# Graph network of four layers: one-hots moved from VectorE to ScalarE, products cut in four, a reduction written as additions of halves

### What does this kernel compute?

```python
# layer 1, twice (F = 64, then 32): 8 of 125 kernels per edge
z = einsum('ni,kio->nko', x, W)
msg = einsum('es,eso->eo', basis, z[col[:, None] * K + idx])     # s: 8
out = segment_sum(msg, row) / max(deg, 1)
# layer 2: 9 kernels per edge
messages = einsum('ek,ei,kio->eo', basis, x[row], weight)        # k: 9
out = zeros.at[col].add(messages)
# layer 3: 34 values of a node table per edge, no product
segment_sum(table[col], row)
```

### What was edited?

The one-hots of `local_phase` are made on ScalarE: a Square of (node number - source) per tile into a bf16 buffer, then one ReLU of 1 minus that for the group. The two products of a group in `spline_conv` become four of half the size. In `nine_kernels` the product becomes four of a quarter, and the reduction becomes additions of 4, 2, 1 kernels onto as many others, and the ninth kernel last.

```diff
 def local_phase(...):
+    square = carve(EP, [3, G, P], BF16)
...
-    @block.vector
-    def _(v):
-        with v.Fori(0, ROUNDS) as i:
+    @block.scalar
+    def _(a):
+        with a.Fori(0, ROUNDS) as i:
             for x in range(3):
                 g = 3 * i + x
-                v.wait_ge(s[f"scattered{x}"], i + 1)
-                v.tensor_tensor(local[:, x], bc(iota_n[:, None, :], [EP, G, P]),
-                                bc(srcl[:, bass.ds(g * G, G)][:, :, None], [EP, G, P]), ALU.is_equal).then_inc(s[f"onehot{x}"], 1)
-                if message:
+                a.wait_ge(s[f"scattered{x}"], i + 1)
+                for k in range(G):
+                    o = a.activation(square[:, x, k, :], iota_n[:, :], ACT.Square, bias=srcl[:, bass.ds(g * G + k, 1)], scale=-1.0)
+                o.then_inc(s["squared"], 1)
+                a.wait_ge(s["squared"], g + 1)
+                a.activation(local[:, x], square[:, x], ACT.Relu, bias=1.0, scale=-1.0).then_inc(s[f"onehot{x}"], 1)
+
+    if message:
+        @block.vector
+        def _(v):
+            with v.Fori(0, ROUNDS) as i:
+                for x in range(3):
+                    v.wait_ge(s[f"scattered{x}"], i + 1)
                     env["message"](v, env, x, i)
 def spline_conv(env):
...
             for d1 in range(2):
-                o = v.tensor_tensor(prod[:, :, 4 * d1:4 * d1 + 4], rows[:, x, :, line * d1:line * d1 + 4 * F]..., 
-                    bc(weights[:, :, 4 * d1:4 * d1 + 4, None], [EP, G, 4, F]), ALU.mult)
+                for few in (slice(0, G // 2), slice(G // 2, G)):
+                    o = v.tensor_tensor(prod[:, few, 4 * d1:4 * d1 + 4], rows[:, x, few, line * d1:line * d1 + 4 * F]...,
+                        bc(weights[:, few, 4 * d1:4 * d1 + 4, None], [EP, G // 2, 4, F]), ALU.mult)
 def nine_kernels(env):
...
-        v.tensor_tensor(prod, rows[:, x]..., bc(weights[:, :, None], [EP, G * 9, C]), ALU.mult).then_inc(s["products"], 1)
-        v.wait_ge(s["products"], g + 1)
-        v.tensor_reduce(msg[:, x], prod.rearrange("p (g k) f -> p g f k", k=9), AX.X, ALU.add).then_inc(s[f"message{x}"], 1)
+        for few in range(4):
+            here = slice(few * G * 9 // 4, (few + 1) * G * 9 // 4)
+            o = v.tensor_tensor(prod[:, here], rows[:, x, few * G // 4:(few + 1) * G // 4]...,
+                                bc(weights[:, here, None], [EP, G * 9 // 4, C]), ALU.mult)
+        o.then_inc(s["products"], 1)
+        v.wait_ge(s["products"], 4 * g + 1)
+        by_kernel = prod.rearrange("p (g k) f -> p g k f", k=9)
+        for n, half in enumerate((4, 2, 1)):
+            v.tensor_tensor(by_kernel[:, :, 0:half], by_kernel[:, :, 0:half], by_kernel[:, :, half:2 * half], ALU.add
+                            ).then_inc(s["products"], 1)
+            v.wait_ge(s["products"], 4 * g + n + 2)
+        v.tensor_tensor(msg[:, x], by_kernel[:, :, 0], by_kernel[:, :, 8], ALU.add).then_inc(s[f"message{x}"], 1)
```

More of the change, by code:

```diff
@@ L711, in _ @@
                         env["sp"](sp)
-        local_sems = {k: sem("local_" + k) for k in ["window", "products"] + [f"{k}{x}" for k in ("message", "onehot", "scattered")
+        local_sems = {k: sem("local_" + k) for k in ["window", "products", "squared"] + [f"{k}{x}" for k in ("message", "onehot", "scattered")
                                                                                for x in range(3)]}
@@ L999, in message @@
                 for d1 in range(2):
-                    o = v.tensor_tensor(prod[:, :, 4 * d1:4 * d1 + 4], rows[:, x, :, line * d1:line * d1 + 4 * F].rearrange(
-                        "p g (k f) -> p g k f", k=4), bc(weights[:, :, 4 * d1:4 * d1 + 4, None], [EP, G, 4, F]), ALU.mult)
+                    for few in (slice(0, G // 2), slice(G // 2, G)):
+                        o = v.tensor_tensor(prod[:, few, 4 * d1:4 * d1 + 4], rows[:, x, few, line * d1:line * d1 + 4 * F].rearrange(
+                            "p g (k f) -> p g k f", k=4), bc(weights[:, few, 4 * d1:4 * d1 + 4, None], [EP, G // 2, 4, F]), ALU.mult)
                 o.then_inc(s["products"], 1)
@@ L1525, in message @@
                 v.wait_ge(s[f"z{x}"], 16 * G * i + 16 * G)
-                v.tensor_tensor(prod, rows[:, x].rearrange("p g (k f) -> p (g k) f", k=9), bc(weights[:, :, None], [EP, G * 9, C]),
-                                ALU.mult).then_inc(s["products"], 1)
-                v.wait_ge(s["products"], g + 1)
-                v.tensor_reduce(msg[:, x], prod.rearrange("p (g k) f -> p g f k", k=9), AX.X, ALU.add).then_inc(s[f"message{x}"], 1)
+                for few in range(4):
+                    here = slice(few * G * 9 // 4, (few + 1) * G * 9 // 4)
+                    o = v.tensor_tensor(prod[:, here], rows[:, x, few * G // 4:(few + 1) * G // 4].rearrange("p g (k f) -> p (g k) f", k=9),
+                                        bc(weights[:, here, None], [EP, G * 9 // 4, C]), ALU.mult)
[7 more added lines that the diff above has]
+                v.tensor_tensor(msg[:, x], by_kernel[:, :, 0], by_kernel[:, :, 8], ALU.add).then_inc(s[f"message{x}"], 1)
             env["message"] = message
```

### Where does the old version spend its time?

One profiled execution on the slowest core, in us unless ns is written; L12 is line 12 of the kernel. 1 busy time (PEld: TensorE's weight loads), 2 busy tenths in 40 slices (PEclk: granted clock), 3 DMA queues, 4 the chain that ended last, 5 costly groups with the idle time before them and its releaser, 6 DMA issues. The chain is left out here.

```text
span 9878.1 us, 87195 instructions
## 1 busy us (share of the span) xinstructions
PE 4816.8 (49%) x22020; PEld 3051.5 (31%) x22027; DVE 6095.4 (62%) x9048; ACT 3117.8 (32%) x7643; POOL 5983.6 (61%) x5692
## 2 busy tenths in 40 slices
PE   6210064654333327777777749333335677743333
PEld 3210053543222223444444423222223333322222
DVE  6100196335989869999999964455547999941111
ACT  0840002331000006777777753000003666620000
POOL 3777500002777737777777730677765777757775
PEclk5555587776555557888888875555557999975555
DMA  1000001998777741111111118655552333320001
GB/s 32 4 4 4 20 0 27 294 293 255 224 222 223 223 116 20 20 20 20 20 20 20 20 9 279 181 162 160 161 140 83 99 99 98 99 32 14 14 14 12
DMA packets 340671, 927.96 MB, mean 94 GB/s; under 512 B 157224, under 2 KB 191296, under 8 KB 327829
## 3 DMA queue, kind: packets, MB, share of 16 engines
q0 software_dynamic: 260032, 608.93, 24.3%
q1 hardware_dynamic: 80552, 318.17, 10.4%
HBM read 641.94 MB, written 284.76 MB: 94 GB/s over the span
## 5 line engine op out<-in xcount | busy, mean ns | idle before, releaser
L742 POOL DMA_INDIRECT work<-z_tab,idxz x1632 | 1860.2, 1140 | 2016.0 <-ACTq L733 1519.3
L695 PE MATMUL ps<-work 128*128 128x391 bf16 x9792 | 1924.3, 358 | 909.1 <-ACT work L658 686.0
L768 PE MATMUL ps<-work 128*64 128x125 f32 (+2 forms) x4896 | 1104.8, 415 | 2340.0 <-DVE work L1007 1637.6
L768 PEld LDWEIGHTS ps<-work 128*64 128x64 f32 (+2 forms) x4896 | 860.0, 190 | 2586.0 <-issue 2502.5
L695 PEld LDWEIGHTS ps<-work 128*128 128x128 bf16 x9792 | 1003.8, 105 | 1836.8 <-ACT work L658 751.9
L658 ACT ACTIVATE work<-work 128x96 bf16<-128x96 bf16 x4488 | 1211.5, 360 | 118.0 <-DVE work L623 114.7
L593 POOL DMA_INDIRECT work<-zl_tab,idx x816 | 954.4, 1170 | 374.5 <-issue 263.1
L1000 DVE TENSOR_TENSOR work<-work,basis 128x1024 f32<-128x1024 f32 x612 | 724.4, 1225 | 647.2 <-DMA work<-z_tab,idxz 646.6
L593 POOL DMA_INDIRECT work<-h_tab,idx x816 | 776.6, 952 | 370.9 <-issue 248.4
L278 POOL DMA_INDIRECT rec_tab<-basis,idx x782 | 778.9, 996 | 351.1 <-issue 246.5
L742 POOL DMA_INDIRECT work<-y_tab,idx x816 | 798.2, 978 | 318.3 <-issue 248.4
(11 more groups left out here) (296 smaller groups left out, 6295.4 us busy)
## 6 DMA issues: line engine op xcount, KB each, us to landing
z_tab<-work SPq DMA_DIRECT2D x100, 1680.0 KB
z_tab<-work SPq DMA_DIRECT2D x100, 700.0 KB
work<-z_tab,idxz POOLq DMA_INDIRECT x1632, 4.0
work<-ew_tab SPq DMA_DIRECT2D x102, 256.0 KB
z_tab<-work SPq DMA_DIRECT2D x100, 195.0 KB
work<-h_tab,idx POOLq DMA_INDIRECT x816
work<-t_tab,idx POOLq DMA_INDIRECT x816
work<-zl_tab,idx POOLq DMA_INDIRECT x816, 2.8
```

Of the source, the lines that this page charges most:

```text
L695: mm = pe.matmul(ps[:, 2 * u + h, 0:HW], w, ohr[:, x, k, h * HW:(h + 1) * HW], start=False, stop=False, skip_group_check=True)
L742: gp.indirect_dma_start(rows[:, x, k, :], None, table, bass.IndirectOffsetOnAxis(ap=idx[:, g * G + k:g * G + k + 1], axis=0)).then_inc(s[f ...
L768: mm = pe.matmul(flat[0:F, bass.ds(to[k], P)], out_of(x, k), local[:, x, k, :], start=False, stop=False, skip_group_check=True)
```

### What were the times without the change?

| | |
|---|---|
| time, median of 3 | 9893.12 us (9891.65 to 9899.06) |
| the profiled execution | 9879.64 us, span 9878.1 us |
| busy: PE, DVE, ACT, POOL | 4816.8, 6095.4, 3117.8, 5983.6 us |
| gathers L742 from z_tab (e2, e3), x1632 | mean 1140 ns |
| gathers L742 from y_tab (e5), x816 | mean 978 ns |
| gathers L593 from zl_tab (e4), x816 | mean 1170 ns |
| one-hot L751, 128x500 (e2), 128x1000 (e3, e5) | mean 687 and 1203 ns |
| product L1000, 128x1024, two a group (e2, e3) | mean 1225 ns |
| additions L1005, 128x1024, 128x512; L1007, 128x256 | mean 1225, 692, 425 ns |
| product L1526, 128x2304 (e4) | mean 2558 ns |
| reduction L1529, 128x2304 to 128x256 (e4) | mean 4119 ns |

### What happened to the run time?

New time over old: 0.9687, so faster.

The median fell from 9893.97 us to 9586.33 us, a ratio of 0.9687 with an interval of 0.9671 to 0.9704: 3.1% faster, 307.6 us. The profiled executions have spans of 9878.1 and 9592.3 us, 285.8 us apart.

A forecast was written before the change was run, and what follows sets the result against it. The prediction took GpSimd's back-to-back gathers, some held by VectorE operations, to bound all four stages. Its terms, -25, -90, -100 and -70 us, summed to -285 us, giving 9605 us, range 9500 to 9720.

The forecast's parts named there:

- The hold sets the time, not VectorE's busy time: All four gather stages: gathers starting inside some VectorE operations are held; VectorE's saved time counts only where gathers run sooner.
- The stage of the last layer loses its only holder, 25 us: Last layer's gathers: they lose about 0.03 us each to their only holder, which goes; about -25 us.
- The second stage, 100 us: 64-feature messages: VectorE, with 5.1 us of work per group, becomes the limit at about 5.35 us; -100 us.
- The third stage, 90 us: 32-feature messages: comparison goes, products hold at most 0.65 us instead of 1.2; about 0.9 us per group, -90 us.
- strongest way to slower: Additions hold like products, nine-kernel stage loses 1 us more per group, shorter products catch as many gathers elsewhere; 9950 us.
- The nine-kernel stage, 70 us: Nine-kernel stage: product's hold falls from 1.7 us to two or three of 0.3 us, additions may hold; -70 us.
- The fear that additions would hold where the reduction did: Nine-kernel stage: the four two-operand additions, 2.8 us for 4.1 us of reduction, may hold gathers the reduction let pass.
- The sum: All four stages: terms of -25, -90, -100 and -70 us add up to -285 us.

### Why was the prediction right, and where it missed?

The main cause: GpSimd issues one gather after the other in all four stages that the change touches, and a gather that starts while VectorE runs certain operations is held until that operation is over. The change took those holds away or cut them. From the first to the last gather it saved 97 us in the second stage (messages of 64 features), 64 us in the third (32 features), 98 us in the nine-kernel stage and 28 us in the stage of the last layer, in all 287.5 us. The spans of the profiled executions differ by 285.8 us. All of it is in the gathers' own durations, which shrank by 287.2 us; the issue between them stayed the same. The forecast was 9605 us; the measured median is 9586.33 us, 307.6 us below that of the kernel before.

- **The hold sets the time, not VectorE's busy time: right.** With the nine-kernel sum alone turned into additions, VectorE had 16 us less to do in each 150 us of that stage and the time did not move (9884.46 against 9891.01 us). With the products alone cut, VectorE had more to do and the kernel took 9731.32 us. With multiplications of two operands put beside the last layer's gathers, the 34 that started 0.07 us or more into one took 2.15 to 3.31 us instead of 0.94; a longer reduction lengthened none of 115.

  The Trainium skill, page SBUF — State Buffer, section "Who interferes with whom", says that a VectorE instruction with two SBUF inputs contends with a GpSimd instruction that reads SBUF, and that a reduction on trn2 never does. The multiplication and the reduction above agree with both.

- **The stage of the last layer loses its only holder, 25 us: right.** It became 28.4 us shorter, and 28.5 us with the one-hots alone on ScalarE. ScalarE, 52 us busy in 150, held no gather: mean 943 ns.

- **The second stage, 100 us: the size was near by luck, one step failed.** The prediction put VectorE at the limit there, at 5.35 us per group of four gathers, from 5.1 us of work (its terms, four products of 0.65 us and 2.4 us of additions, add up to 5.0). The period came to 5.38 us (1098.5 us over 204 groups), but VectorE was busy for only 4.8 us of it and waited for rows (0.45 us ahead of a product), while GpSimd's gaps were the 0.30 us of issue. What is left over the 5.0 us of four undisturbed gathers is holds: over the stage, gathers that started during a product lost 57 us to them (time above the 0.945 us of an undisturbed gather, here and below) and those that started during an addition 23 us.

- **The third stage, 90 us: over-sized, 64 us measured.** Two things went into that term: the comparison gone and the products' hold halved. The step that failed is that the additions were given no hold there: the gathers that started during one lost 0.1 us before and 44.8 us after, more than the 32.1 us that the cut products still cost. With the one-hots moved alone the stage became 48.7 us shorter and with the products cut alone 43.4 us; together they gave 64. The holds do not add up, because a held gather shifts those that follow. With long products the next gathers came just before each addition and were let through; with short ones, in the group read, the product held one for 0.51 us and the first addition another for 0.60 us. Additions that hold gathers as products do were in the prediction's strongest way to slower, but for the nine-kernel stage.

- **The nine-kernel stage, 70 us: under-sized, 98 us measured.** The products' hold was forecast to fall from 1.7 us to two or three of 0.3 us per group; gathers that started during a product lost 163.7 us in the stage before (1.6 us per group) and 56.6 us after (0.55 us per group). The fear that additions would hold where the reduction did not cost little here: gathers that started during an addition lost 11.8 us in the stage. That is a matter of when they start, as the third stage shows. Cutting the products alone gave 52.5 us and the additions alone 2.4 us. Cutting alone ran into VectorE, 146.93 us busy in 150: it gave buffers back late, 15.2 us in the stage, and with hardly a pause it held 20 gathers for over 3.8 us each. The additions took that away. Here each part needs the other.

- **The sum.** The terms came to 285 us and the four stages of the profiled executions to 287.5: the third stage fell short of its term by 26 us and the nine-kernel stage exceeded its own by 28, so the errors cancel, and the nearness of the sum is in part luck. The same stage with the same code differed by up to 16 us between runs (the second stage, 1195.6 and 1211.3 us), as it depends on where gathers fall against VectorE's operations; the smaller differences above are no more certain than that.

### What carries over to other kernels?

Where GpSimd issues gathers back to back, look in the timeline for the few that are long and for the VectorE operation that each started in; the median and the busy shares hide it. Give such operations to ScalarE, cut them, or use a form that the trace shows to let gathers pass. Then look again at which operations hold now, as cut products left additions that hold, and at who is the limit: the cut alone brought VectorE there, and an addition tree worth nothing by itself was then worth some 45 us.

### What did the runs show of the hardware that was not expected?

- A copy of 2304 floats with one SBUF operand, put beside the last layer's gathers, holds them as well, and also later in their course. The gather that had started 0.06 us before the copy ended 0.12 us after it; one that started 0.13 us into a copy took 2.05 us and ended 0.82 us after it, as with a multiplication. A multiplication does not lengthen a gather that is already under way: one that started only 0.04 us into it took 0.94 us. The Trainium skill, page SBUF — State Buffer, section "A bandwidth-pool intuition that's wrong (but worth ruling out)", gives a DMA issued by GpSimd beside a VectorE copy as blocked until the copy's end and about 115 ns more. The 0.12 us agree with that, the 0.82 us of a gather that starts inside the copy do not. Why the two cases differ was not tried.
- A gather can be held across several operations that follow each other without a pause. With the products cut alone, one of the nine-kernel stage took 3.85 us, to 0.83 us after the last of four products of about 0.69 us, where others were released between two of them. What decides between the two stays open.
